# Banks for late transposed scores, tile-wise last expert results, and an earlier first comparison, in one fused layer kernel

## The chip, the core and the metric

The kernel runs on one core of a Trainium2 chip. The metric is the device time of one execution in microseconds (us). Engines are named as the profile names them: PE is TensorE, DVE is VectorE, ACT is ScalarE, POOL is GpSimd, SP is SyncE, which here only issues transfers.

## The reference

Four residual steps on x of shape (2, 1024, 128), each behind a layer norm: windowed attention, a mixture of experts, a small state-space layer, and the same mixture of experts again with the same weights. Cut to what matters:

```python
x = x + attn_a(layernorm(x))     # 16 heads of 8, each query sees keys within 64 positions
x = x + ffn(layernorm(x))        # W1, b1, W2, b2 of 8 experts
x = x + attn_b(layernorm(x))     # convolution, projection, scan over time
x = x + ffn(layernorm(x))        # the same router and expert weights again

def ffn(tokens):
    probs = softmax(tokens @ router_w.T); idx, p = argmax(probs), max(probs)
    # within an expert the tokens rank by falling p; those beyond a capacity of 320 go to expert 0
    final_e = where(rank_in_expert < capacity, idx, 0)
    return sum over e of where(final_e == e, relu(tokens @ W1[e] + b1[e]) @ W2[e] + b2[e], 0)
```

## The kernel before, in words

The order on each engine is written out by hand; semaphores join the engines. PSUM has eight banks.

**Attention.** There are 32 blocks of 64 queries. PE makes the scores of a block (`scores`, banks 0 to 3), DVE takes their negated maxima, POOL splits these into bf16 parts, PE turns them (`maxima_turn`, bank 7), DVE copies them to `mt`, and SP writes them by four small transfers for each pair of blocks into rows of `qs` (`maxima_rows`, L226). Then PE makes the scores a second time, transposed and with the maximum already subtracted (`scores_T`); each of its calls, two to a block, fills two banks, which ACT turns into probabilities (`probs`, L442). These transposed scores take banks 4, 5 and 6 in turn. `times_v(i)` (L925) multiplies the probabilities of a pair of blocks by the values into bank 7; ACT copies the result (`out_T`, L449), PE turns it back into the same bank (`out_back`, L939), and DVE divides by the sum (`out_norm`, L605 and L607). The step loop counts t from 0 to 34; scores run seven blocks ahead, so from t = 25 on there are none left to make. `times_v(i)` stands at t = 2i + 3. It needs the probabilities of blocks up to 2i + 2.

**Mixture of experts,** two times (f = 0 and 1). The top probability of each token is spread along a row (`prow`, 2048 tokens) by sixteen PE transposes into banks 0 to 3 (L1029); ACT copies chunks 0 and 2, DVE chunks 1 and 3 (L698). Then DVE compares the row with each token's probability in 32 steps, the first 16 with the first half of the row and the last 16 with the second half (`compare`, L711 to L715); PE counts with the result (`counts`, L1022), and between the counts works at expert 0, which takes all tokens (`expert0`, L1004 and L1013). The counts give each token a slot, POOL scatters the tokens to DRAM (L368), SP loads them back by expert (L266), and for each of experts 1 to 7 PE turns them (L1050), makes the hidden layer (L1060) and the result in three tiles of 128, 128 and 64 tokens (L1080). DVE adds the bias for the three tiles (L767), and POOL scatters each tile to DRAM by an indirect transfer (L373). When all are out, SP loads the sum back (L291).

Before, `w1` and `w2` hold two experts; SP loads each expert's two weight matrices (256 KB each) while the loop runs, in both mixtures (L254, L261). All zero fills of the DRAM buffers are issued behind the last maxima rows (L242).

```python
out = [bank[4 + (2 * u + r) % 3] for r in range(HALF)]      # scores_T, u = 2 b + c
if u >= 1:
    pe.wait_ge(exp_ok, 2 * u - 1)
```

Of the kernel before, what the change touches and what calls it, by code (L numbers as in the profile page):

```python
# [18 lines left out]
P = 128  # L19
NB, T, D = 2, 1024, 128  # L20
TOK = NB * T
NT = TOK // P
# [13 lines left out]
Q = 64  # L36
# [24 lines left out]
A_EPS = 1e-4  # L61

# [6 lines left out]
def build(nc, a):  # L69
    ctx = ExitStack()  # L70
    with ctx:
# [67 lines left out]
        w1, w2 = sb("w1", [D, 2, FF]), sb("w2", [P, 2, FC * D])  # L139
# [31 lines left out]
        w1_in, w2_in = ([sem(f"{n}_loaded{b}") for b in range(2)] for n in ("w1", "w2"))  # L171
# [10 lines left out]
        def _(sp):  # L182
# [52 lines left out]

            for i in range(NT):
# [4 lines left out]
            for f in range(2):  # L241
                sp.dma_start(ex_in[f][0:SLOTS, :], a["empty"]).then_inc(zeroed[f], 16)  # L242
                sp.dma_start(ex_out[f][0:TOK, :], a["zeros"]).then_inc(zeroed[f], 16)

            def experts(f):
                S = f_sems[f]

                def weights1(e):

                    if e == 2:  # L250
                        sp.wait_ge(S["h0"], FC * NCH)
                    elif e > 2:
                        sp.wait_ge(S["h"], FC * (e - 2))
                    sp.dma_start(w1[:, e % 2, :], a["W1"][e]).then_inc(w1_in[e % 2], 16)  # L254

                def weights2(e):
                    if e == 2:
                        sp.wait_ge(S["y0"], NCH)
                    elif e > 2:
                        sp.wait_ge(S["y"], e - 2)  # L260
                    sp.dma_start(w2[:, e % 2, :].rearrange("p (c d) -> p c d", c=FC), a["W2"][e].rearrange("(c p) d -> p c d", p=P)).then_inc(w2_in[e % 2], 16)  # L261
# [6 lines left out]
                if f == 1:  # L268
                    sp.wait_ge(f_sems[0]["y"], E - 1)
                for e in range(2):  # L270
                    weights1(e)
                    weights2(e)
# [3 lines left out]
                weights1(2)  # L276
                weights2(2)
                for e in range(1, E - 2):
                    weights1(e + 2)
                    if e + 3 < E:  # L280

                        sp.wait_ge(S["gt"], e)
                        sp.wait_ge(S["number"], e)
                        tokens(e + 3)
                    weights2(e + 2)
# [17 lines left out]
        def _(pool):  # L303
# [57 lines left out]
            def experts(f):  # L361
                S = f_sems[f]

                pool.wait_ge(zeroed[f], 16 * 2)
                for t in range(NT):
                    if t % TPB == 0:
                        pool.wait_ge(S["slot"], t // TPB + 1)
                    nc.gpsimd.indirect_dma_start(ex_in[f], bass.IndirectOffsetOnAxis(ap=slot_i[:, t:t + 1], axis=0), xn[:, t, :], None).then_inc(S["scattered"], 16)  # L368

                for e in range(1, E):  # L370
                    pool.wait_ge(S["yg"], e)
                    for j, (at, m) in enumerate(CAPT):
                        nc.gpsimd.indirect_dma_start(ex_out[f], bass.IndirectOffsetOnAxis(ap=number[0:m, e, j:j + 1], axis=0), yg[0:m, e % 2, j, :], None).then_inc(S[f"yg_out{e % 2}"], 16)  # L373
# [15 lines left out]
        def _(act):  # L389
# [41 lines left out]
            def probs(b):  # L431
# [3 lines left out]
                for c in range(2):  # L435
# [4 lines left out]
                    for r in range(HALF):  # L440
                        got = bank[4 + (2 * u + r) % 3][:, 0:2 * KEYS].rearrange("p (g k) -> p g k", g=2)
                        nc.scalar.activation(prT[:, b % RING, c, 2 * r:2 * (r + 1), cols], got[:, :, cols], ACT.Exp).then_inc(exp_ok, 1)  # L442

            def out_T(i):
# [4 lines left out]
                nc.scalar.copy(oT[:].rearrange("p g q -> p (g q)"), bank[7][:, 0:2 * P]).then_inc(oT_ok, 1)  # L449
# [81 lines left out]
        def _(dve):  # L531
# [69 lines left out]
            def out_norm(i):  # L601

                dve.wait_ge(o_back, i + 1)
                back = bank[7][:, 2 * P:].rearrange("p (n w) -> p n w", w=32)[:, :, 0:PAIR].rearrange("p n (m w) -> p n m w", m=2)
# [66 lines left out]
            def experts(f):  # L671
# [87 lines left out]
                for e in range(1, E):  # L759
# [59 lines left out]
        def _(pe):  # L819
# [80 lines left out]
            def scores_T(b, c):  # L900
# [11 lines left out]
            def times_v(i):  # L912
# [3 lines left out]
                if i > 0:  # L916
                    pe.wait_ge(on_ok, i)
                pe.wait_ge(mt_ok, min(i + 4, NT))
                pe.wait_ge(exp_ok, 4 * (keys[-1] + 1))
                for c in range(2):  # L920
                    for k in keys:
                        own = [q for q in (first, last) if q in window(k)]
                        at, s = P * c + Q * (own[0] - first), own[0] - k + 1
                        for g in range(4):
                            ins = mm(bank[7][32 * g:32 * g + PAIR, at:at + Q * len(own)], vv[:, k, c, g, :], prT[:, k % RING, c, g, Q * s:Q * (s + len(own))],  # L925
# [10 lines left out]
            def out_back(i):  # L936

                for c in range(2):
                    ins = tr(bank[7][:, P * (2 + c):P * (3 + c)], oT[:, c, :], ident[:])  # L939
# [53 lines left out]
            def experts(f):  # L993
                S = f_sems[f]
                def expert0(i):

                    c, k = i // FC, i % FC
                    if c < NCH:
                        if i == 0:
                            pe.wait_ge(S["lg"], 1)  # L1000
                            pe.wait_ge(w1_in[0], 16 * (E // 2 * f + 1))
# [3 lines left out]
                    if c > 0:  # L1005
                        c, t = c - 1, k
                        if t == 0:
                            pe.wait_ge(w2_in[0], 16 * (E // 2 * f + 1))
# [27 lines left out]
                pe.wait_ge(S["prow_v"], NCH // 2)  # L1036
                for u in range(NB * NT):
                    counts(u)
# [14 lines left out]
                def hidden_of(e):  # L1053
                    b = e % 2
                    pe.wait_ge(S["gT"], e)
                    pe.wait_ge(w1_in[b], 16 * (E // 2 * f + e // 2 + 1))
                    for k in range(FC):
                        if e >= 2:
                            pe.wait_ge(S["r"], FC * (e - 2) + k + 1)
                        mm(bank[2 + k][:, 0:CAP], w1[:, b, P * k:P * (k + 1)], xgT[:, b, :], start=True, stop=True).then_inc(S["h"], 1)  # L1060
# [5 lines left out]
                for e in range(1, E):  # L1066
# [5 lines left out]
                    pe.wait_ge(w2_in[b], 16 * (E // 2 * f + e // 2 + 1))  # L1072
# [3 lines left out]
                    elif e >= 3:  # L1076
                        pe.wait_ge(S["yg"], e - 2)
                    for j, (at, m) in enumerate(CAPT):
                        for k in range(FC):
                            ins = mm(bank[6 + b][0:m, D * j:D * (j + 1)], hT[:, b, k, at:at + m], w2[:, b, D * k:D * (k + 1)], start=k == 0, stop=k == FC - 1)  # L1080
                    ins.then_inc(S["y"], 1)
# [97 lines left out]
```

## Time and profile before

| what | us |
|---|---|
| median of 3 runs | 442.7 (441.87 to 442.99) |
| the profiled execution | 439.57 |
| its span, from the first to the last instruction | 437.8 |
| attention, until PE starts to project its result (L990) | 0 to 144.9 |
| first mixture, until the first sum is loaded back | to 267.9 |
| state-space layer with its norms and the router's | to 327.0 |
| second mixture | to 437.8 |

Busy shares of the span: PE 75%, DVE 52%, ACT 41%, POOL 28%. No engine is the bound throughout, so a change is read from its own stage: which wait ends last there.

### The profile page before, as it was taken

The numbers are of one execution on the slowest core, as the hardware profiler recorded it, in microseconds if no ns is written. First come the engines' busy times: TensorE is split into PE (matmuls) and PEld (weight loads), VectorE is DVE, ScalarE is ACT, GpSimd is POOL, SyncE is SP. The second block draws the span as 40 slices with busy tenths as digits, with TensorE's granted clock in tenths as the row PEclk, the third lists the DMA queues.
The fourth block names the chain that finished last, engine by engine and source line by source line (L and its number), as shares of the span: only waits on it lengthen the run. The fifth ranks groups of instructions, "written<-read, shape, count | busy, mean of one in ns | idle before, by whom it ended". The sixth has DMA issues, their size and how long they took to land.

```text
span 437.8 us, 10337 instructions
## 1 busy us (share of the span) xinstructions
PE 329.2 (75%) x4342; PEld 241.3 (55%) x4342; DVE 226.4 (52%) x638; ACT 178.4 (41%) x369; POOL 122.0 (28%) x147
## 2 busy tenths in 40 slices
PE   0765798888867787689999960680697689999940
PEld 0433466666645584467868750320684467777840
DVE  5369877777711617994171114238717993231112
ACT  4461167666774453013263311656252013264300
POOL 7321100000040230066214463600200066224460
PEclk9898579999998957589999995596556589999995
DMA  8999500120039300011235416000000011244316
GB/s 208 173 204 202 117 5 5 32 58 9 5 107 312 89 0 0 2 32 43 68 100 166 125 59 201 0 0 0 0 1 1 1 38 38 76 150 145 116 36 195
DMA packets 36446, 34.17 MB, mean 78 GB/s; under 512 B 6208, under 2 KB 31344, under 8 KB 36240
## 3 DMA queue, kind: packets, MB, share of 16 engines
q1 hardware_dynamic: 34032, 29.10, 25.5%
q0 software_dynamic: 2368, 4.41, 3.1%
q8 instruction: 34, 0.56, 0.5%
q14 instruction: 12, 0.10, 0.1%
HBM read 21.62 MB, written 9.86 MB: 72 GB/s over the span
## 4 chain that ended last, share of the span: by engine, by line
PE 51%; DVE 28%; ACT 9%; DMA 4%; issue 3%; POOL 2%; SPq 2%; POOLq 0%; DVEq 0%
PE psum L1080 7%; PE psum L1060 6%; PE psum L925 5%; PE psum L1013 5%; DVE stacks L713 5%; DVE stacks L711 4%; PE psum L871 4%; PE psum L1004 4%; ACT split L442 3%; DVE negm L590 3%; PE psum L884 3%; PE psum L838 3%; ACT xn L401 3%; PE psum L852 2%; PE psum L827 2%
## 5 line engine op out<-in xcount | busy, mean ns | idle before, releaser
L442 ACT ACTIVATE split<-psum 128x384 f32<-128x384 f32 (+1 forms) x128 | 54.1, 474 | 35.6 <-PE psum L884 35.5
L590 DVE TENSOR_REDUCE negm<-psum 128x4 f32<-128x768 f32 (+1 forms) x64 | 56.4, 918 | 15.6 <-PE psum L884 15.5
L373 POOL DMA_INDIRECT ex_out<-yg,number x42 | 39.4, 939 | 63.3 <-DVE yg L767 54.1
L368 POOL DMA_INDIRECT ex_in<-xn,slot_i x32 | 33.7, 1053 | 75.8 <-DVE slot_i L730 67.3
L474 ACT ACTIVATE stacks<-psum,b 128x512 f32<-128x512 f32 x32 | 22.0, 687 | 69.4 <-PE psum L1004 69.4
L871 PE MATMUL psum<-band,eye 64*64 64x256 bf16 x448 | 36.2, 311 | 15.8 <-ACT split L442 8.6
L827 PE MATMUL psum<-ident,xn 128*128 128x128 f32 x64 | 17.2, 422 | 38.9 <-ACT xn L401 38.9
L884 PE MATMUL psum<-stacks 64*64 64x192 bf16 (+1 forms) x1024 | 45.1, 262 | 0.2 <-issue 0.2
L491 ACT ACTIVATE stacks<-psum,b 128x320 f32<-128x320 f32 x56 | 29.5, 527 | 34.2 <-PE psum L1060 33.8
L1080 PE MATMUL psum<-w,stacks 128*128 128x128 f32 (+1 forms) x336 | 42.6, 280 | 0.0
L401 ACT ACTIVATE xn<-x,ln_shift,ln_rstd 128x128 f32<-128x128 f32 x64 | 26.3, 483 | 39.7 <-DVE ln_shift L555 39.5
L1004 PE MATMUL psum<-xT,w 128*128 128x512 f32 x64 | 40.8, 724 | 0.8 <-DVE lg L675 0.8
L1013 PEld LDWEIGHTS psum<-w,stacks 128*128 128x128 f32 x256 | 34.3, 200 | 12.8 <-issue 12.6
L1080 PEld LDWEIGHTS psum<-w,stacks 128*128 128x128 f32 (+1 forms) x336 | 38.1, 173 | 3.0 <-issue 0.3
L767 DVE TENSOR_TENSOR yg<-psum,b 128x128 f32<-128x128 f32 (+1 forms) x42 | 9.5, 282 | 57.5 <-PE psum L1080 57.5
L313 POOL TENSOR_TENSOR ln_rstd<-ln_var,ln_power 128x4 f32<-128x4 f32 x16 | 17.5, 1094 | 66.9 <-DVE ln_var L549 66.9
L827 PEld LDWEIGHTS psum<-ident,xn 128*128 128x128 f32 x64 | 11.9, 222 | 42.1 <-ACT xn L401 32.9
L1013 PE MATMUL psum<-w,stacks 128*128 128x128 f32 x256 | 34.5, 284 | 0.0
L1060 PE MATMUL psum<-xgT,w 128*128 128x320 f32 x112 | 33.4, 444 | 0.0
L884 PEld LDWEIGHTS psum<-stacks 64*64 64x64 bf16 x1024 | 31.6, 118 | 1.1 <-issue 0.4
L871 PEld LDWEIGHTS psum<-band,eye 64*64 64x64 bf16 x448 | 14.2, 111 | 31.5 <-DVE negm L590 12.1
L1022 PE MATMUL psum<-ohb,stacks 128*128 128x8 bf16 x512 | 20.2, 169 | 15.0 <-DVE stacks L715 11.8
(146 smaller groups left out, 497.0 us busy)
## 6 DMA issues: line engine op xcount, KB each, us to landing
w<-in_W SPq DMA_DIRECT2D x32, 256.0 KB, 3.1
stacks<-split SPq DMA_DIRECT2D x24, 128.0 KB, 4.2
stacks<-split SPq DMA_DIRECT2D x12, 256.0 KB, 6.7
ex_in<-in_empty SPq DMA_DIRECT2D x2, 1128.8 KB, 9.4
stacks<-ex_out SPq DMA_DIRECT2D x8, 256.0 KB, 3.7
xg<-ex_in SPq DMA_DIRECT2D x28, 64.5 KB, 2.1
x<-in_x SPq DMA_DIRECT2D x4, 256.0 KB, 3.4
stacks<-in_zero_row SPq DMA_DIRECT2D x2, 512.0 KB, 7.8
```

Of the source, the lines that this page charges most:

```text
L368: nc.gpsimd.indirect_dma_start(ex_in[f], bass.IndirectOffsetOnAxis(ap=slot_i[:, t:t + 1], axis=0), xn[:, t, :], None).then_inc(S["scattere ...
L373: nc.gpsimd.indirect_dma_start(ex_out[f], bass.IndirectOffsetOnAxis(ap=number[0:m, e, j:j + 1], axis=0), yg[0:m, e % 2, j, :], None).then_ ...
L401: ins = nc.scalar.activation(xn[:, t, 0:D], x[:, t, :], ACT.Identity, bias=lnmr[:, t:t + 1], scale=lrstd[:, t:t + 1])
L442: nc.scalar.activation(prT[:, b % RING, c, 2 * r:2 * (r + 1), cols], got[:, :, cols], ACT.Exp).then_inc(exp_ok, 1)
L590: V.tensor_reduce(negm[:, (b // 2) % 2, b % 2, :, 2 * c:2 * (c + 1)], psum[:, 2 * (u % 2):2 * (u % 2) + 2, 0:2 * KEYS].rearrange("p r (g k ...
L827: ins = tr(bank[c % 2][:, P * t:P * (t + 1)], xn[:, TPC * c + t, 0:D], ident[:])
L871: mm(to[:, :, 0:3:2, :], eye[Q * r:Q * (r + 1), :], band[Q * r:Q * (r + 1)], start=True, stop=False, skip_group_check=True)
L884: ins = mm(out[r][Q * m:Q * (m + 1), at:at + Q * len(keys)], fixed[own, j, Q * b:Q * (b + 1)], moving[own, j, Q * keys[0]:Q * (keys[-1] + ...
L1004: mm(bank[4 + k % 2], w1[:, 0, P * k:P * (k + 1)], xcols(c), start=True, stop=True).then_inc(S["h0"], 1)
L1013: ins = mm(bank[6 + c % 2][:, D * t:D * (t + 1)], hT[:, c % 2, k, P * t:P * (t + 1)], w2[:, 0, D * k:D * (k + 1)], start=k == 0, stop=k == ...
L1060: mm(bank[2 + k][:, 0:CAP], w1[:, b, P * k:P * (k + 1)], xgT[:, b, :], start=True, stop=True).then_inc(S["h"], 1)
L1080: ins = mm(bank[6 + b][0:m, D * j:D * (j + 1)], hT[:, b, k, at:at + m], w2[:, b, D * k:D * (k + 1)], start=k == 0, stop=k == FC - 1)
```

## The change

Five edits go together. (1) Transposed scores with a number n = 2u + r of 102 or more (from t = 25, c = 1 on) take banks 0 to 5 in turn, and `times_v` of odd i from 13 on uses bank 6 in place of 7. (2) For experts 6 and 7 PE signals each of the three tiles, and the second tile goes to bank 0 or 1; for all experts DVE signals each tile, and POOL waits for each. (3) DVE copies chunk 1, starts the comparisons with the first half, and copies chunk 3 after three of them. (4) `w1` and `w2` hold all eight experts; SP loads them once, one matrix behind each `maxima_rows(i)`, and the constants from i = 3 on, two at a time. (5) The zero fill for the second mixture waits until the first router result is copied.

```diff
+WIDE = 102
+SIX = 13
+def bank_T(n):
+    return 4 + n % 3 if n < WIDE else (n - WIDE) % 6
+def bank_V(i):
+    return 6 if i >= SIX and i % 2 else 7
+def bank_Y(e, j):
+    return e % 2 if e >= E - 2 and j == 1 else 6 + e % 2
...
             for i in range(NT):
                 maxima_rows(i)
-                if 6 <= i < 12:
-                    constants(3 * (i - 6), 3 * (i - 5))
+                if 3 <= i < 14:
+                    constants(2 * (i - 3), 2 * (i - 2))
+                if i % 2 == 1:
+                    weights1(i // 2)
+                else:
+                    weights2(i // 2)
...
+            zeros(0)
+            sp.wait_ge(f_sems[0]["lg"], 1)
+            zeros(1)
...
                 for e in range(1, E):
-                    pool.wait_ge(S["yg"], e)
                     for j, (at, m) in enumerate(CAPT):
+                        pool.wait_ge(S["yg"], len(CAPT) * (e - 1) + j + 1)
                         nc.gpsimd.indirect_dma_start(ex_out[f], ...
...
-                for c in range(1, NCH, 2):
+                def row_half(n):
+                    c = 2 * n + 1
                     dve.wait_ge(S["prow_t"], c + 1)
                     V.tensor_copy(prow[:, CH * c:CH * (c + 1)], bank[c]).then_inc(S["prow_v"], 1)
-                dve.wait_ge(S["prow"], NCH // 2)
-                dve.wait_ge(S["prow_v"], NCH // 2)
+                row_half(0)
+                dve.wait_ge(S["prow"], 1)
+                dve.wait_ge(S["prow_v"], 1)
...
                 for u in range(NB * NT):
+                    if u == NT:
+                        dve.wait_ge(S["prow"], 2)
+                        dve.wait_ge(S["prow_v"], 2)
                     compare(u)
+                    if u == 2:
+                        row_half(1)
...
-                    dve.wait_ge(S["y"], e)
...
                     for j, (at, m) in enumerate(CAPT):
-                        ins = V.tensor_tensor(yg[0:m, b, j, :], bank[6 + b][0:m, D * j:D * (j + 1)], b2[0:m, D * e:D * (e + 1)], ALU.add)
-                    ins.then_inc(S["yg"], 1)
+                        dve.wait_ge(S["y"], len(CAPT) * (e - 1) + j + 1)
+                        V.tensor_tensor(yg[0:m, b, j, :], bank[bank_Y(e, j)][0:m, D * j:D * (j + 1)], b2[0:m, D * e:D * (e + 1)], ALU.add).then_inc(S["yg"], 1)
...
-                if u >= 1:
-                    pe.wait_ge(exp_ok, 2 * u - 1)
-                out = [bank[4 + (2 * u + r) % 3] for r in range(HALF)]
+                for n in (2 * u, 2 * u + 1):
+                    if before_T(n) is not None:
+                        pe.wait_ge(exp_ok, before_T(n) + 1)
+                    elif n >= WIDE and n % 2 == 0:
+                        pe.wait_ge(neg_ok, 2 * NBLK - 1 + (n - WIDE) // 2)
+                out = [bank[bank_T(2 * u + r)] for r in range(HALF)]
...
-                if i > 0:
-                    pe.wait_ge(on_ok, i)
+                if before_V(i) is not None:
+                    pe.wait_ge(on_ok, before_V(i) + 1)
+                elif i > 0:
+                    pe.wait_ge(exp_ok, WIDE)
...
                     for j, (at, m) in enumerate(CAPT):
+                        if e >= E - 2 and j == 2:
+                            pe.wait_ge(S["yg"], len(CAPT) * (e - 1) + 1)
```

PE at t = 25 and 26, before: two transposed scores, `times_v(11)`, and the next transposed scores. In brackets stand the semaphores that a row waits for; `probs_T` counts ACT's activations, `negmax` DVE's maxima, `on` the outputs that DVE has divided.

```order
L871 MATMUL psum<-band,eye 64x2x2x64 [waits probs_T,maxima_in1]
L871 MATMUL psum<-band,eye 64x2x2x64 x3
L884 MATMUL psum<-stacks 64x192 x8
L871 MATMUL psum<-band,eye 64x2x2x64 [waits probs_T]
L871 MATMUL psum<-band,eye 64x2x2x64 x3
L884 MATMUL psum<-stacks 64x192 x8
L925 MATMUL psum<-split,vv 18x64 [waits probs_T,negmax_T,on]
```

The same place of PE in the changed kernel (its line numbers differ):

```order
L896 MATMUL psum<-band,eye 64x2x2x64 [waits probs_T,maxima_in1]
L896 MATMUL psum<-band,eye 64x2x2x64 x3
L909 MATMUL psum<-stacks 64x192 x8
L896 MATMUL psum<-band,eye 64x2x2x64 [waits negmax]
L896 MATMUL psum<-band,eye 64x2x2x64 x3
L909 MATMUL psum<-stacks 64x192 x8
L955 MATMUL psum<-split,vv 18x64 [waits probs_T,negmax_T,on]
```

No instruction has moved; the second pair of transposed scores now waits for maxima that DVE took long before, and not for ACT.

DVE at the start of the comparisons in the first mixture, before (`stacks` holds the row and the comparisons, `prow_t` counts PE's transposed chunks):

```order
L698 COPY stacks<-psum 128x512 [waits prow_t_0] x2
L713 TENSOR_SCALAR stacks<-stacks,r_prob 128x896 [waits prow_v_0,prow_0]
L715 SCALAR_TENSOR_TENSOR stacks<-stacks,r_prob,earlier 128x128
L711 TENSOR_SCALAR stacks<-stacks,r_prob 128x128
L713 TENSOR_SCALAR stacks<-stacks,r_prob 128x768
```

The same place of DVE in the changed kernel:

```order
L717 COPY stacks<-psum 128x512 [waits prow_t_0]
L734 TENSOR_SCALAR stacks<-stacks,r_prob 128x896 [waits prow_v_0,prow_0]
L736 SCALAR_TENSOR_TENSOR stacks<-stacks,r_prob,earlier 128x128
L732 TENSOR_SCALAR stacks<-stacks,r_prob 128x128
L734 TENSOR_SCALAR stacks<-stacks,r_prob 128x768
L736 SCALAR_TENSOR_TENSOR stacks<-stacks,r_prob,earlier 128x128
L732 TENSOR_SCALAR stacks<-stacks,r_prob 128x256
L734 TENSOR_SCALAR stacks<-stacks,r_prob 128x640
L736 SCALAR_TENSOR_TENSOR stacks<-stacks,r_prob,earlier 128x128
L717 COPY stacks<-psum 128x512 [waits prow_t_0]
```

The second copy has moved behind three comparisons.

## Rows read from the trace of the kernel before

**Rows 1.** The page: the span, and the chain that ended last by engine.
```profile
span 437.8 us, 10337 instructions
...
PE 51%; DVE 28%; ACT 9%; DMA 4%; issue 3%; POOL 2%; SPq 2%; POOLq 0%; DVEq 0%
```
**Rows 2.** Stretches of attention: busy PE, PEld, DVE, ACT, POOL, granted clock, DMA, GB/s.
```profile
60.00:80.00 20.00, 17.79 (x595) 13.33 (x585) 13.88 (x24) 14.13 (x34) 1.25 (x6) 1.00 0.05 12
...
118.00:131.00 13.00, 9.13 (x270) 6.25 (x270) 3.35 (x10) 9.80 (x23) 5.24 (x4) 1.00 0.27 91
131.00:135.50 4.50, 4.23 (x90) 3.16 (x90) 0.00 (x0) 2.21 (x7) 0.00 (x0) 0.62 1.00 353
```
**Rows 3.** Timeline of PE late in attention: start, length, what, idle before and its releaser.
```profile
120.89 0.30 PE L871 MATMUL psum<-band,eye 64*64 64x256 bf16 x4 [0.58 <-ACT split L442]
...
121.28 1.51 PE L925 MATMUL psum<-split,vv 128*18 128x64 f32 x64
...
126.48 1.52 PE L925 MATMUL psum<-split,vv 128*18 128x64 f32 x64
...
131.60 2.74 PE L925 MATMUL psum<-split,vv 128*18 128x64 f32 x64
...
137.82 0.74 PE L925 MATMUL psum<-split,vv 128*18 128x64 f32 x23
...
141.43 1.29 PE L925 MATMUL psum<-split,vv 128*18 128x64 f32 x48 [0.74 <-DVE on L607]
```
**Rows 4.** Timeline of ACT in the same stretch.
```profile
119.19 0.87 ACT L442 ACTIVATE split<-psum 128x384 f32<-128x384 f32 x2 [0.27 <-PE psum L884]
...
122.87 0.37 ACT L449 COPY oT<-psum 128x256 f32<-128x256 f32 x1 [0.59 <-PE psum L925]
...
124.39 0.87 ACT L442 ACTIVATE split<-psum 128x384 f32<-128x384 f32 x2 [0.27 <-PE psum L884]
...
139.82 0.37 ACT L449 COPY oT<-psum 128x256 f32<-128x256 f32 x1 [1.22 <-PE psum L925]
```
**Rows 5.** Timeline of DVE's row copies, both mixtures, and a stretch as in rows 2.
```profile
168.63 0.69 DVE L698 COPY stacks<-psum 128x512 f32<-128x512 f32 x1 [2.06 <-PE psum L1029]
...
169.88 0.69 DVE L698 COPY stacks<-psum 128x512 f32<-128x512 f32 x1 [0.56 <-PE psum L1029]
...
333.43 0.69 DVE L698 COPY stacks<-psum 128x512 f32<-128x512 f32 x1 [0.84 <-PE psum L1029]
...
172.00:176.00 4.00, 2.33 (x39) 1.39 (x35) 4.00 (x13) 0.69 (x1) 0.00 (x0) 1.00 0.00 0
```
**Rows 6.** Timelines of the last experts (second mixture, one first-mixture row), and the page's additions.
```profile
413.16 0.68 DVE L767 TENSOR_TENSOR yg<-psum,b 128x128 f32<-128x128 f32 x3 [4.96 <-PE psum L1080]
...
414.11 0.96 POOL L373 DMA_INDIRECT ex_out<-yg,number  x1 [2.34 <-DVE yg L767]
...
415.31 5.96 PE L1080 MATMUL psum<-w,stacks 128*128 128x128 f32 x48
...
416.64 0.90 POOL L373 DMA_INDIRECT ex_out<-yg,number  x1 [0.31 <-issue]
...
419.27 0.96 POOL L373 DMA_INDIRECT ex_out<-yg,number  x1 [1.73 <-DVE yg L767]
...
256.41 0.96 POOL L373 DMA_INDIRECT ex_out<-yg,number  x1 [1.72 <-DVE yg L767]
...
L767 DVE TENSOR_TENSOR yg<-psum,b 128x128 f32<-128x128 f32 (+1 forms) x42 | 9.5, 282 | 57.5 <-PE psum L1080 57.5
```
**Rows 7.** Transfers: weights on the page; maxima rows in chain and timeline; who needs them.
```profile
w<-in_W SPq DMA_DIRECT2D x32, 256.0 KB, 3.1
...
51.90 1.69 DMA stacks<-mt
...
80.59 2.69 SPq L226 DMA_DIRECT2D stacks<-mt  x4
...
87.03 0.30 PE L871 MATMUL psum<-band,eye 64*64 64x256 bf16 x4 [0.41 <-ACT split L442]
```

More of the change, by code:

```diff
@@ L61, with before_T, before_V @@
 A_EPS = 1e-4
+WIDE = 102
+SIX = 13
+def bank_T(n):
+    return 4 + n % 3 if n < WIDE else (n - WIDE) % 6
+def before_T(n):
+    return max((m for m in range(n) if bank_T(m) == bank_T(n)), default=None)
+def bank_V(i):
+    return 6 if i >= SIX and i % 2 else 7
+def before_V(i):
+    return max((j for j in range(i) if bank_V(j) == bank_V(i)), default=None)
+def bank_Y(e, j):
+    return e % 2 if e >= E - 2 and j == 1 else 6 + e % 2
 def window(b):
@@ L170, in build @@
             for f in range(2)]
-        w1_in, w2_in = ([sem(f"{n}_loaded{b}") for b in range(2)] for n in ("w1", "w2"))
+        w_in = [sem("expert0_loaded"), sem("experts_loaded")]
         returned = [sem(f"experts_returned{c}") for c in range(NCH)]
@@ L234, in constants, with weights1, weights2, zeros @@
                     sp.dma_start(dst[:], src).then_inc(consts, 16)
+            def weights1(e):
+                sp.dma_start(w1[:, e, :], a["W1"][e]).then_inc(w_in[min(e, 1)], 16)
+            def weights2(e):
+                sp.dma_start(w2[:, e, :].rearrange("p (c d) -> p c d", c=FC), a["W2"][e].rearrange("(c p) d -> p c d", p=P)).then_inc(w_in[min(e, 1)], 16)
             for i in range(NT):
                 maxima_rows(i)
-                if 6 <= i < 12:
-                    constants(3 * (i - 6), 3 * (i - 5))
-            for f in range(2):
+                if 3 <= i < 14:
[4 more added lines that the diff above has]
+                    weights2(i // 2)
+            def zeros(f):
                 sp.dma_start(ex_in[f][0:SLOTS, :], a["empty"]).then_inc(zeroed[f], 16)
                 sp.dma_start(ex_out[f][0:TOK, :], a["zeros"]).then_inc(zeroed[f], 16)
+            zeros(0)
+            sp.wait_ge(f_sems[0]["lg"], 1)
+            zeros(1)
             def experts(f):
                 S = f_sems[f]
[L248 to L261, printed above, removed]
                 def tokens(e):
@@ L275, in experts @@
                     tokens(e)
[L276 to L285, printed above, removed]
+                for e in range(4, E):
+                    sp.wait_ge(S["gt"], e - 3)
+                    sp.wait_ge(S["number"], e - 3)
+                    tokens(e)
                 sp.wait_ge(S["x0"], 1)
@@ L448, in out_T @@
                     act.wait_ge(o_back, i)
-                nc.scalar.copy(oT[:].rearrange("p g q -> p (g q)"), bank[7][:, 0:2 * P]).then_inc(oT_ok, 1)
+                nc.scalar.copy(oT[:].rearrange("p g q -> p (g q)"), bank[bank_V(i)][:, 0:2 * P]).then_inc(oT_ok, 1)
             act.wait_ge(v_ok, NCH)
@@ L603, in out_norm @@
                 dve.wait_ge(o_back, i + 1)
-                back = bank[7][:, 2 * P:].rearrange("p (n w) -> p n w", w=32)[:, :, 0:PAIR].rearrange("p n (m w) -> p n m w", m=2)
+                if i > 0:
+                    dve.wait_ge(on_ok, i)
+                back = bank[bank_V(i)][:, 2 * P:].rearrange("p (n w) -> p n w", w=32)[:, :, 0:PAIR].rearrange("p n (m w) -> p n m w", m=2)
                 V.reciprocal(rden[:], back[:, :, :, DH]).then_inc(rden_ok, 1)
@@ L924, in times_v @@
                         for g in range(4):
-                            ins = mm(bank[7][32 * g:32 * g + PAIR, at:at + Q * len(own)], vv[:, k, c, g, :], prT[:, k % RING, c, g, Q * s:Q * (s + len(own))],
+                            ins = mm(bank[bank_V(i)][32 * g:32 * g + PAIR, at:at + Q * len(own)], vv[:, k, c, g, :], prT[:, k % RING, c, g, Q * s:Q * (s + len(own))],
                                      start=k == keys[0], stop=k == keys[-1], skip_group_check=True)
@@ L938, in out_back @@
                 for c in range(2):
-                    ins = tr(bank[7][:, P * (2 + c):P * (3 + c)], oT[:, c, :], ident[:])
+                    ins = tr(bank[bank_V(i)][:, P * (2 + c):P * (3 + c)], oT[:, c, :], ident[:])
                 ins.then_inc(o_back, 1)
@@ L1059, in hidden_of @@
                             pe.wait_ge(S["r"], FC * (e - 2) + k + 1)
-                        mm(bank[2 + k][:, 0:CAP], w1[:, b, P * k:P * (k + 1)], xgT[:, b, :], start=True, stop=True).then_inc(S["h"], 1)
+                        mm(bank[2 + k][:, 0:CAP], w1[:, e, P * k:P * (k + 1)], xgT[:, b, :], start=True, stop=True).then_inc(S["h"], 1)
                 tokens_T(1)
```

27 lines of the change are left out of this document (12 added, 15 removed).

## The prediction, made before the changed kernel was run

> **What bounds the kernel now.** First I read the page's head and its chain: PE holds 51% of the chain that ended last and DVE 28%, in a span of 437.8 us [rows 1]; so the bound changes from stage to stage. Then I read the stretches and the timelines at the three places that the edits touch, and there looked only at the idle time in front of an instruction and at what ended it.
>
> Late in attention PE is not full: from 60 to 80 us it was busy 17.79 of 20 us, from 118 to 131 us only 9.13 of 13 us [rows 2]. The reason stands in the brackets: transposed scores wait for ACT to empty a bank (0.58 us before the one at 120.89), and `times_v`, queued behind them on PE, starts late [rows 3]. It needs the probabilities of block 2i + 2 alone, which for `times_v(11)` ACT had finished by 119.19 + 0.87 = 120.06 [rows 4]; it started at 121.28 [rows 3]. So PE's own order, held by three banks, sets the period.
>
> At the start of the comparisons DVE is the bound: once they run it is busy 4.00 of 4 us, and before them it idles 0.56 us (first mixture) and 0.84 us (second) between its two row copies, waiting for PE's last transposes [rows 5].
>
> At the end of each mixture POOL is the bound: its scatters follow each other at (416.64 - 414.11) / 2 = 1.26 us, except for one gap of 1.73 us (1.72 in the first mixture) before expert 6's first, in which it waits for DVE, and DVE for all three tiles [rows 6].
>
> **The change, part by part.** *Late banks.* With six banks the transposed scores of a pair no longer wait for ACT, and the loop closes over `times_v`, ACT's copy and the two pairs of activations of block 2i + 2: 1.52 for `times_v` [rows 3], 0.08 to the copy (121.28 + 1.51 to 122.87), 0.37 for it, 2 x 0.87 for the activations with no gap between them [rows 4], and 0.07 for the signal back, for which I take the first gap again: 3.8 us a period. Before, `times_v(11)` to `(15)` start at 121.28, 126.48, 131.60, 137.82 and 141.43 [rows 3]: periods of 5.20, 5.12, 6.22 and 3.61. The first start gains the 0.58 us of the wait in front of it; then 5.20 - 3.8 = 1.4, 5.12 - 3.8 = 1.3 and 6.22 - 3.8 = 2.4. The last, `times_v(15)`, waited 0.74 us for DVE's division [rows 3], which shared bank 7; with bank 6 it doesn't. Sum: 0.6 + 1.4 + 1.3 + 2.4 + 0.7 = **6.4 us**. Within this, `times_v(13)` took 2.74 us where its neighbours take 1.5 [rows 3], because the granted clock fell to a mean of 0.62 between 131 and 135.5 us, toward 1.2 GHz from 2.4, after the stretch in which PE was busy 0.70 of the time; in the stretch in which it was busy 0.89 of the time the clock stayed at 1.00 [rows 2]. The shorter period packs the same PE work into less time (9.13 of 13 us times 5.2 / 3.8 is an estimate of 0.96), so I count the fall as gone. If it stays, this part gives 6.4 - (2.74 - 1.52) = 5.2 us. Upward: between 137.82 and ACT's copy at 139.82 lie 2.0 us against 1.6 at `times_v(11)` [rows 3, 4]; if that goes as well, 6.8 us.
>
> The Trainium skill ("TensorE: Matmul & The Clock Gate", Part 1) says that throttled is the engine's default and activity lifts it. By that rule the part gives 6.4 us, and by a clock that fell whatever PE did, 5.2; the rows on the two stretches agree with the rule.
>
> *First comparison.* DVE copies chunk 1 and starts, since chunk 0, transposed ahead of it, is copied by ACT beside it. The second copy (0.69 us) is only moved behind three comparisons; what goes is the idle time between the copies: 0.56 + 0.84 = **1.4 us** [rows 5]. PE still waits for both of ACT's copies before its first count, which runs beside the first comparisons. If the count came late, DVE's fifth comparison would wait for it, so the lower end is 0. After the comparisons PE works off expert 0, and all that follows moves with it.
>
> *Tile-wise last results.* The three additions of an expert take 0.68 us, one takes 0.28 [rows 6]. POOL may start expert 5 after the first: 0.68 - 0.28 = 0.40 us earlier. Expert 6's first tile is a third of the way through 24 of PE's 48 matmuls from 415.31: 5.96 / 48 x 8 = 1.0 us, then 0.28 for the addition and the 0.27 us that now lie between the additions and POOL (413.16 + 0.68 to 414.11), so it is ready at 416.9. POOL, moved up, is free for it at 414.11 - 0.40 + 3 x 1.26 = 417.5. So its scatters run without a gap: 1.73 - 0.30 = 1.43 and 1.72 - 0.30 = 1.42 us go, where 0.30 is the usual pause [rows 6]. With 2 x 0.40 that is **3.65 us**. PE's new wait before the third tile is for an addition that ends at 416.6, before the second tile does (417.3), so it costs nothing; without that cover it would be 0.28 us on PE, which POOL's queue hides. The waits that POOL gains have no row; 0 to 0.1 us each, over the nine scatters in the chain, puts the lower end at 3.65 - 2 x 0.9 = 1.85. I take 0, since a pause of 0.30 us between scatters is there already.
>
> *Weights and zeros.* Of 32 loads [rows 7] 16 fall away, and the tokens' loads no longer stand between them in SP's queue; PE's expert loop waited for neither, so this gains 0. SP now issues one matrix behind each four maxima rows: 2.69 / 4 = 0.67 us of its queue; with the rows and two constants that is 7 issues or 4.7 us in a period of about 5.5, so the next rows aren't held. The rows themselves may be: a 256 KB load takes 3.1 us to land, the last of four rows 1.69 us [rows 7]. Issued at 80.59, the rows of pair 7 are there by 80.59 + 2.69 - 0.63 + 1.69 = 84.3, and are needed at 87.03, by block 13: 2.7 us of cover [rows 7]. A load issued ahead of these rows lands before the last of them is issued or little later, so I take 0; a load that held up the rows at the very start, where PE waits for them, costs up to 0.67. The second zero fill waits on SP for the first router result; behind it in the queue stand only the token loads, due after the scatters, and no transfers run beside it: 0.
>
> Sum: 6.4 + 1.4 + 3.65 = 11.45 us off a span of 437.8. That execution took 439.57 us, the median of the runs is 442.7, which is 3.1 above; I take the same microseconds off the median: 442.7 - 11.45 = **431.2 us**.
>
> **The rivals.** *The clock still falls late in attention.* For it: what lowered it isn't shown to be PE's idle time alone. Against: the two stretches of rows 2. Time: 431.2 + 1.2 = 432.4.
>
> *One of the large terms comes by half or not at all.* Either ACT and PE still hand over with gaps, so that the late period falls only half way from 5.2 to 3.8 (half of 6.4 is 3.2), or POOL's scatters slow down and its 3.65 is lost. For it: both sums stack gaps of under 0.1 us. Against: ACT's row at 122.87 shows how short they are. Time: about 431.2 + 3.4 = 434.6.
>
> *The weights hold up the maxima rows, slower than before.* If each set of rows waits for the load in front of it, it is late by 3.1 + 0.67 = 3.77 us; beyond the cover of 2.7 that is 1.07 us in each of about 13 pairs, 13.9 us, against a gain of 11.45: 442.7 + 2.4 = 445.1. It decides once the delay is over 2.7 + 11.45 / 13 = 3.6 us. Against it: PE's only waits for rows are at the start, though constants are loaded between the rows before.
>
> A rule of the Trainium skill speaks for this one ("DMA: Bandwidth & Descriptors", Queues, rings and completion order): each DMA engine takes the descriptors of a ring in order, so rows issued behind a load on the same queue stand behind it. No row of before has a 256 KB load just ahead of maxima rows.
>
> *It does nothing:* each gap reappears one wait further on, and the time stays at 442.7.
>
> **How the numbers follow.** Chances: the forecast 0.60, the clock 0.18, a term missing 0.16, held rows 0.03, nothing 0.03. 0.3% of 442.7 is 1.3 us, about what a measurement of this kernel can tell from no change. The first three cases are faster: 0.94; nothing: 0.03; held rows: 0.03. The forecast's own range is 430 to 432.4, from the 0.4 us of the hole upward and the start of the rows downward. The range to hold eight times in ten goes from 429 to 435.5: low by the 0.4 and some overlap not counted, high to the missing term with one more microsecond.
>
> **What would show it.** In the changed kernel's trace: `times_v(11)` to `(14)` about 3.8 us apart, without the 2.74; no idle time before `times_v(15)`; DVE going from its first row copy into comparisons; POOL's last nine scatters at 1.26 us with no gap; maxima rows awaited only near 51 to 54 us. Wrong would make it: waits for `mt` rows at odd blocks through attention, scatters at more than 1.26 us, or PE at 1.2 GHz through expert 0, which no edit touches but which runs right behind the comparisons.

## The result, and the profile after

The changed kernel took 438.13 us (median of 20 runs, 433.54 to 442.89), the kernel before 441.75 (20 runs, 438.39 to 443.50). The ratio is **0.9895, with an interval of 0.987 to 0.9921**: about 4.6 us faster, where 11.45 us and a time of 431.2 (429.0 to 435.5) had been forecast. The ratio leaves out five of the changed kernel's twenty executions, which were more than 1.5% above its fastest; by the medians the gain is 3.6 us. The profiled execution took 438.60 us.

The page's head and chain answer to [rows 1]; the columns are the same.

```profile
span 436.8 us, 10375 instructions
...
PE 51%; DVE 25%; ACT 8%; issue 5%; DMA 5%; POOL 3%; SPq 2%; POOLq 0%; DVEq 0%
```

Three numbers moved that the prediction had no place for. "Issue", time in which an engine waits for nothing that the profile shows, went from 3% to 5%. There are 38 more instructions. And the first maxima on DVE, before which no edit does anything, come at 39.16 us against 37.07: PE rose to 2.4 GHz one chunk later in the projections. That differs from run to run (36.16 to 39.16 us in these two profiles and the fourteen below), so stages are compared by their lengths from here on, not by their times of day.

The timeline of PE late in attention answers to [rows 3]: `times_v(10)` to `(15)`, one of the weight loads (PEld) of `times_v(14)`, and the start of the transposes behind attention (L955 and L1009 are L925 and L979 of before moved down).

```profile
120.63 1.52 PE L955 MATMUL psum<-split,vv 128*18 128x64 f32 x64
125.28 1.52 PE L955 MATMUL psum<-split,vv 128*18 128x64 f32 x64
129.41 1.52 PE L955 MATMUL psum<-split,vv 128*18 128x64 f32 x64
133.31 1.51 PE L955 MATMUL psum<-split,vv 128*18 128x64 f32 x64 [0.29 <-ACT split L457]
...
137.18 0.09 PEld L955 LDWEIGHTS psum<-split,vv 128*18 128x18 f32 x1 [0.69 <-DVE on L624]
141.80 2.77 PE L955 MATMUL psum<-split,vv 128*18 128x64 f32 x64 [5.14 <-issue]
145.66 1.60 PE L955 MATMUL psum<-split,vv 128*18 128x64 f32 x48
...
148.04 1.04 PE L1009 MATMUL psum<-ident,on 128*128 128x128 f32 x8
```

`times_v(11)` follows `(10)` by 4.65 us; the two periods behind it, forecast at 3.8, are 4.13 and 3.90, and `times_v(13)` takes 1.51, not 2.74. At 137.18 PE loads the first weights of `times_v(14)`, so every wait in front of it is over, and then it stands still until 141.80, "issue". It comes back at half clock (2.77). From `times_v(10)` to `(13)` the late banks had earned 3.0 us (12.68 in place of 15.68, as before `(10)` starts at 115.92); to `(15)` 0.5 is left (25.03 in place of 25.51).

What ran then shows in SP's queue, by its timeline,

```profile
131.62 0.58 SPq L279 DMA_DIRECT2D ex_in<-in_empty  x1
132.24 0.59 SPq L280 DMA_DIRECT2D ex_out<-in_zeros  x1
```

and in the view of the transfers in the 8.5 us around the hole, from 130.5 to 139 us (all packets; each queue with kind, packets, MB and share; issues with their KB and the time to landing):

```profile
DMA packets 235, 2.47 MB, mean 291 GB/s; under 512 B 59, under 2 KB 59, under 8 KB 187
q1 hardware_dynamic: 235, 2.47, 80.5%
...
ex_in<-in_empty SPq DMA_DIRECT2D x1, 1128.8 KB, 7.3
ex_out<-in_zeros SPq DMA_DIRECT2D x1, 9.3
```

All 235 packets are of that one queue, SP's; none belongs to the queue that the page calls "instruction" (34 packets, 0.56 MB in the whole run, so 16 KB each). From 62 us on such a packet comes every 3.6 to 5.6 us in the rest of attention; here, in slices of half a microsecond, they stand at 120.5, 126.0, 130.0, then 139.0. PE starts again 2.6 us after that one (139.17).

At the comparisons (answering to [rows 5]) DVE goes from the first row copy into comparisons, and the second copy lies among them, as forecast:

```profile
173.18 0.69 DVE L717 COPY stacks<-psum 128x512 f32<-128x512 f32 x1 [2.06 <-PE psum L1058]
173.98 0.69 DVE L734 TENSOR_SCALAR stacks<-stacks,r_prob 128x896 bf16<-128x896 f32 x1
...
176.82 0.69 DVE L717 COPY stacks<-psum 128x512 f32<-128x512 f32 x1
```

At the end of the mixtures ([rows 6]) POOL's gap of 1.73 us before expert 6 is a pause of 0.30:

```profile
414.73 0.96 POOL L388 DMA_INDIRECT ex_out<-yg,number  x1 [2.35 <-DVE yg L793]
...
417.26 0.90 POOL L388 DMA_INDIRECT ex_out<-yg,number  x1 [0.30 <-issue]
418.47 0.96 POOL L388 DMA_INDIRECT ex_out<-yg,number  x1 [0.30 <-issue]
419.73 0.96 POOL L388 DMA_INDIRECT ex_out<-yg,number  x1 [0.30 <-DVE yg L793]
```

From the first maxima to the transposes behind attention it takes 148.04 - 39.16 = 108.88 us, before 143.49 - 37.07 = 106.42: in this execution attention got 2.5 us longer. The rows of before for this length:

```profile
37.07 3.95 DVE L590 TENSOR_REDUCE negm<-psum 128x4 f32<-128x512 f32 x5
...
143.49 1.04 PE L979 MATMUL psum<-ident,on 128*128 128x128 f32 x8
```

So there were two questions: what stops PE at 137, and why had the middle of attention, `times_v(0)` to `(10)`, grown from 54.9 to 58.2 us?

### The profile page after: what moved, and what is told of

The parts are those of the page before. It is cut to its first block, busy times and chain, and to the rows that moved or that the text cites. A ratio compares the mean times of both kernels' runs of the same rounds, so it can differ in the third digit from the quotient of the medians.

```text
span 436.8 us, 10375 instructions
## 1 busy us (share of the span) xinstructions
PE 328.3 (75%) x4342; PEld 241.9 (55%) x4342; DVE 227.3 (52%) x638; ACT 177.6 (41%) x369; POOL 122.0 (28%) x147
## 4 chain that ended last, share of the span: by engine, by line
PE 51%; DVE 25%; ACT 8%; issue 5%; DMA 5%; POOL 3%; SPq 2%; POOLq 0%; DVEq 0%
PE psum L1111 9%; PE psum L1090 7%; PE psum L955 6%; DVE stacks L734 5%; PE psum L896 4%; DVE negm L605 3%; PE psum L909 3%; DVE stacks L732 3%; PE psum L1034 3%; PE psum L1042 3%; PE psum L863 3%; ACT split L457 3%; PE psum L877 3%; ACT xn L416 3%; PE psum L852 2%
## 5 line engine op out<-in xcount | busy, mean ns | idle before, releaser
L605 DVE TENSOR_REDUCE negm<-psum 128x4 f32<-128x768 f32 (+1 forms) x64 | 56.4, 919 | 17.3 <-PE psum L909 16.8
```

What stands on the lines that cost most here:

```text
L605: V.tensor_reduce(negm[:, (b // 2) % 2, b % 2, :, 2 * c:2 * (c + 1)], psum[:, 2 * (u % 2):2 * (u % 2) + 2, 0:2 * KEYS].rearrange("p r (g k ...
```

## The experiments

All ratios are to the kernel before, run on the same chip.

### Each edit alone

Theory 1: the transfers that were moved into attention eat the gain. Theory 2: the terms were too large. Four kernels apply to the kernel before the edits (1); (3); (2); and (4) with (5), of the diff shown above, unchanged.

> The kernel before with the six late banks alone; loads, fills, comparisons and last additions as before. Theory 1 (the moved transfers eat the gain): this edit earns most of its term, 5 to 6.4 us, and times_v(11) to (15) stand about 3.8 us apart without a hole. Theory 2 (the term itself was too large): 2 to 3.5 us, with the late period still near 4.5.

**0.9952 (0.9917 to 0.9987), 2.1 us faster.** The time is theory 2's, the late period is not: `times_v(11)`, `(12)` and `(13)` come 4.27 and 3.91 us apart. The hole is there as well, though loads and fills are where they were before (the 4.32 counts from the matmul ahead; the weight load of `times_v(14)` that had passed all waits stands at 133.26, so PE stood still for 3.7 us, and for 4.5 in the changed kernel):

```profile
60.16 1.29 PE L959 MATMUL psum<-split,vv 128*18 128x128 f32 x48
...
116.57 1.52 PE L959 MATMUL psum<-split,vv 128*18 128x64 f32 x64
...
129.39 1.52 PE L959 MATMUL psum<-split,vv 128*18 128x64 f32 x64
137.06 2.76 PE L959 MATMUL psum<-split,vv 128*18 128x64 f32 x64 [4.32 <-issue]
```

And `times_v(0)` to `(10)` takes 116.57 - 60.16 = 56.4 us. No transfer is new there, and in this stretch the edit leaves all banks as they were.

> The kernel before with the early first comparison alone. Theory 1: 1.4 us less (0.56 + 0.84). Theory 2: half of it or nothing, because in the first mixture the tokens' loads then come later than PE wants them: 0.3 to 0.8 us.

**1.0045 (1.0003 to 1.0086), 2.0 us slower.** Neither theory. Not all of it need lie at the comparisons: in its profile attention, which the edit doesn't touch, takes 109.7 us in place of 106.4, with a hole of 3.32 us in `times_v(14)`. On the comparisons see below.

> The kernel before with the tile-wise last results alone. Theory 1: 3.65 us less, and POOL's last nine scatters of each mixture at 1.26 us without a gap. Theory 2: 1.9 us, POOL still pausing or its scatters longer.

**0.9915 (0.9882 to 0.9947), 3.75 us faster**: theory 1. POOL's last scatters follow at 1.26 us.

> The kernel before with only the loads moved: 16 weight loads behind maxima rows in place of 32, the first zero fill behind the last rows, the second behind the first router result. Theory 1 (the transfers hold up what PE is fed by, and PE stands still in attention with nothing to wait for): 3 to 6 us slower than before, with holes on PE that no engine's result ends. Theory 2 (they cost nothing, the other terms were too large): within 1 us of before.

**0.9954 (0.992 to 0.9988), 2.0 us faster**: neither theory. The loads between the maxima rows did no harm (`times_v(0)` to `(10)` in 54.4 us). Here a single fill stands late in attention, where before there are two and four weight loads. Where the 2.0 us come from its profile doesn't show: attention takes 107.3 us there, 0.9 more than before. There still is a hole, within `times_v(14)`:

```profile
135.17 0.74 PE L940 MATMUL psum<-split,vv 128*18 128x64 f32 x23
137.17 1.42 PE L940 MATMUL psum<-split,vv 128*18 128x128 f32 x41 [1.26 <-issue]
```

The kernel before has a short one at the same place; this row follows the 23 matmuls at 137.82 in [rows 3]:

```profile
138.73 1.05 PE L925 MATMUL psum<-split,vv 128*18 128x128 f32 x41 [0.17 <-issue]
```

The four sum to 5.9 us, near the 4.6 of all together. Theory 1 as stated falls (moving the loads helps), but a new form of it appears. The hole is in every profile with a fill in attention, and it stands at one place of PE's program: behind 23 matmuls of `times_v(14)` in the four profiles without the late banks (1.26 and 3.32 us, and 0.17 in two, that of before among them), and in front of its first matmul with them, where more instructions lie ahead. That is how a boundary in the code would behave. The new theory: PE's next 16 KB of instructions are queued behind the fill. Before, PE came to that place so late that its code had mostly arrived. The four profiles bear this out: where the clock fell in `times_v(13)` (2.74 and 2.77 us) the period to `(14)` is 6.2 us and the hole 0.17, where it did not (1.51 twice) the period is 4.7 and the hole 1.26 and 3.32.

### The fill and the waits

The second suspicion came from the instruction count. `scores_T` now waits two times on the probabilities, once for each bank, where the first wait is implied by the second. Two edits, on the changed kernel:

```diff
-            zeros(0)
             sp.wait_ge(f_sems[0]["lg"], 1)
-            zeros(1)
+            zeros(0)
...
             experts(0)
+            zeros(1)
             experts(1)
```

```diff
-                for n in (2 * u, 2 * u + 1):
-                    if before_T(n) is not None:
-                        pe.wait_ge(exp_ok, before_T(n) + 1)
-                    elif n >= WIDE and n % 2 == 0:
+                held = [before_T(n) + 1 for n in (2 * u, 2 * u + 1) if before_T(n) is not None]
+                if held:
+                    pe.wait_ge(exp_ok, max(held))
+                elif 2 * u >= WIDE:
...
```

> The changed kernel, but the first zero fill is issued behind the first router result and the second between the two mixtures, so that no fill runs in attention. Theory 1 (PE's instruction fetch is queued behind the fill, and times_v(14) waits for its code): the hole of 3.6 to 4.3 us in front of times_v(14) goes, times_v(13) to (14) come within 4.2 us of each other, and the time falls by 3 to 4.5 us against the changed kernel, to a ratio of about 0.980 to the kernel before. Theory 2 (the late end is held by the banks or by the clock): the hole stays and the time moves by less than 1 us, ratio 0.99.

> The changed kernel with one wait on the probabilities in front of each pair of transposed scores (the later of the two) where it has two. Theory 1 (each additional wait costs PE time where it is the bound): times_v(0) to (10) take 54.4 us as in the kernels without the late banks, where the late banks alone took 56.4, and the time falls by about 2 us, ratio 0.985. Theory 2 (the second wait costs nothing, the longer periods come from the loads or from chance): no change, ratio 0.99.

> Both edits: no fill in attention and one wait. Theory 1: the two gains add, 5 to 6.5 us below the changed kernel, ratio 0.975 to the kernel before, and the full 6.4 us of the late banks is there. Theory 2: ratio 0.985 to 0.99.

| ratio to before | fill in attention | fill behind the first router result |
|---|---|---|
| two waits | 0.9895 (0.987 to 0.9921) | 0.9811 (0.9759 to 0.9863) |
| one wait | 0.9895 (0.984 to 0.9949) | 0.9721 (0.9661 to 0.9781) |

The fill: theory 1. Without it PE has no hole, `times_v(14)` follows `(13)` by 4.11 us, and the stretch from 130.5 to 139 us has two instruction packets where the changed kernel had none. The timeline of PE:

```profile
131.23 1.51 PE L955 MATMUL psum<-split,vv 128*18 128x64 f32 x64 [0.29 <-ACT split L457]
135.34 1.52 PE L955 MATMUL psum<-split,vv 128*18 128x64 f32 x64 [0.76 <-ACT split L457]
```

and the queues in that stretch:

```profile
q1 hardware_dynamic: 120, 0.21, 7.1%
q8 instruction: 2, 0.03, 1.5%
```

The single wait moved nothing in the time by itself: theory 2 there, though an interval of 0.984 to 0.9949 leaves room for the 2 us of theory 1. In the stretch that it was meant for, theory 1 holds: the page shows 10330 instructions, 45 fewer, and `times_v(0)` to `(10)` takes 117.26 - 62.90 = 54.4 us in place of 58.2. Then PE runs into a hole, again behind 23 matmuls:

```profile
133.94 0.74 PE L955 MATMUL psum<-split,vv 128*18 128x64 f32 x23 [0.65 <-ACT split L457]
137.82 1.89 PE L955 MATMUL psum<-split,vv 128*18 128x128 f32 x41 [3.14 <-issue]
...
143.90 1.04 PE L1009 MATMUL psum<-ident,on 128*128 128x128 f32 x8
```

45 instructions back from matmul 24, at two instructions for each matmul (a weight load and a product), is matmul 1 or 2: the place moves with the number of instructions ahead of it, as a code boundary does. The hole didn't take what PE saved ahead of it: from the first maxima (39.16 us, as in the changed kernel) to the transposes behind attention it is 143.90 - 39.16 = 104.7 us, 4.1 less than the changed kernel's 108.88. In this profile the gain is lost behind attention, where the stretch from the row's transposes to the tokens' takes 51.76 and 51.58 us in the two mixtures in place of 50.28 and 50.09, with a fall of PE's clock in each (below), and the state-space layer takes longer. Why it goes there isn't shown. With the fill gone as well the single wait gives 2.9 us in attention (139.76 - 36.91 = 102.85 us there with two waits, 99.9 with one) and some 4 by the ratios, where the intervals overlap.

> The kernel before with the fills moved in the same way (behind the first router result, and between the mixtures). Theory 1: PE reaches times_v(14) so late that its code is there or almost there (the hole was 0.17, 0.17, 1.26 and 3.32 us in four profiles without the late banks), so 0.5 to 2 us are gained at most, ratio 0.996 to 0.999. Theory 2: the fill never mattered, ratio 1.000.

**0.9939 (0.9899 to 0.998), 2.7 us faster**, theory 1 with a somewhat larger size: the fills did cost the kernel before something. Its profile doesn't show where; attention takes 106.6 us there, and 106.4 before. Its `times_v(13)` and `(14)` run at half clock (2.77 and 2.68) with no hole at all:

```profile
132.73 2.77 PE L929 MATMUL psum<-split,vv 128*18 128x64 f32 x64
138.70 2.68 PE L929 MATMUL psum<-split,vv 128*18 128x64 f32 x64
...
145.27 1.04 PE L983 MATMUL psum<-ident,on 128*128 128x128 f32 x8
```

### The late banks freed, and the early comparison

> The kernel before with its fills moved out of attention, and the late banks with one wait: no other edit. Theory 1 (the term of the late banks was right, the waits and the fill took it back): 6.4 us less than the kernel before with the fills moved (0.9939), so a ratio of about 0.979, and from the first maxima to the transposes behind attention 99.9 us where that kernel took 106.6. Theory 2 (the late banks are worth the 2 us that they showed alone): ratio 0.989.

**0.9786 (0.9738 to 0.9835): theory 1**, 6.8 us below the kernel before with its fills moved (by the two intervals 4.0 to 9.6). Its rows, to be read against [rows 3]:

```profile
115.43 1.51 PE L963 MATMUL psum<-split,vv 128*18 128x64 f32 x64
120.08 1.52 PE L963 MATMUL psum<-split,vv 128*18 128x64 f32 x64
124.20 1.52 PE L963 MATMUL psum<-split,vv 128*18 128x64 f32 x64 [0.42 <-ACT split L473]
128.10 1.69 PE L963 MATMUL psum<-split,vv 128*18 128x64 f32 x64 [0.39 <-ACT split L473]
132.17 1.51 PE L963 MATMUL psum<-split,vv 128*18 128x64 f32 x64 [0.65 <-ACT split L473]
...
136.60 1.04 PE L1017 MATMUL psum<-ident,on 128*128 128x128 f32 x8
```

Attention from the first maxima on takes 136.60 - 37.13 = 99.5 us, against 145.27 - 38.64 = 106.6 there: 7.2 us.

> No fill in attention, one wait, and the comparisons as before (both halves of the row first). From the transposes of the probability row to those of the first tokens it took 50.17 to 51.05 us in ten mixtures without the early comparison; with it 49.92 to 50.28 in six and 51.57 to 51.77 in four, where PE's clock fell a second time among the comparisons. Theory 1 (the early comparison earns 0.5 us or loses 1 us, nothing on the mean): 50.2 to 51.0 in both mixtures, no second fall, and the time within 1 us of the version with it, ratio 0.972. Theory 2 (it is worth its 1.4 us): 1.4 us above that version, ratio 0.975.

> No fill in attention and one wait, once more, beside the version without the early comparison. Both theories on the waits and the fill: ratio 0.972 again. On the early comparison, theory 1: the other version within 1 us of this one; theory 2: 1.4 us above it.

The version without the early comparison (edit (3) taken back, both halves of the row first) came to **0.9669 (0.9638 to 0.9701)**, that with it to **0.9711 (0.9667 to 0.9755)**: not 1.4 us above but, if anything, below. With the 2.0 us lost above, the term does not show in the time. From the row's transposes to the tokens' it took 50.77 and 50.59 us without it, 51.91 and 51.59 with it.

> No fill in attention, one wait, and the 14 weight loads of experts 1 to 7 issued when attention has ended in place of behind maxima rows. Theory 1 (loads in attention cost PE small holes, 0.45 us in one profile): times_v(0) to (10) in 54.4 in place of 55.0 us, and 0.5 to 1 us less. Theory 2 (the loads only move the trouble: PE's code is then held behind them after attention): a hole there, and 1 to 3 us more.

Here the early comparison is in, and the loads move:

```diff
-                if i % 2 == 1:
-                    weights1(i // 2)
-                else:
-                    weights2(i // 2)
+                if i == 0:
+                    weights2(0)
+                elif i == 1:
+                    weights1(0)
...
+            sp.wait_ge(on_ok, NT)
+            for e in range(1, E):
+                weights1(e)
+                weights2(e)
             sp.wait_ge(f_sems[0]["lg"], 1)
```

**0.9684 (0.9639 to 0.973)**, no hole, `times_v(0)` to `(10)` in 54.5 us. The interval overlaps that of the same version with loads in attention (0.9711), so nothing is decided; theory 2 falls.

> The version with no fill and no late loads in attention, one wait and the early comparison, once more, beside the same without the early comparison. From the row's transposes to the tokens' either 49.9 to 50.3 us (no second fall of the clock) or 51.5 to 52.0 (with one), in each mixture; ratio 0.966 to 0.972.

> The same without the early comparison. Theory 1 (the early comparison is given back by second falls of the clock): 50.2 to 51.1 us from the row's transposes to the tokens' in both mixtures, no second fall, and a time within 1 us of the version with it or below. Theory 2 (the early comparison is worth 1.4 us): 1.4 us above it.

**0.9687 (0.9637 to 0.9738)** with the early comparison, **0.9692 (0.9638 to 0.9745)** without: no difference in time, as theory 1 has it, but the intervals are too wide to tell 0 from 1.4 us here. Theory 1's reason did not show in this pair, whose profiles have no second fall: 50.28 and 50.07 us with, 50.77 and 50.57 without, so 1.0 us less with it.

Over all sixteen profiles, with two mixtures each, the stretch from the row's transposes to the tokens' has a mean of 50.71 us without the early comparison (sixteen mixtures, 50.17 to 51.06) and 50.72 with it: ten at 49.92 to 50.29 (mean 50.13) and six at 51.57 to 51.91. In the six, PE falls toward 1.2 GHz a second time: from 30 to 34 us behind the transposes the granted clock has a mean of 0.57 to 0.64, and of 1.00 in the other 26 mixtures, all sixteen without the early comparison among them. In the two stretches here, from 29 to 34 us behind the transposes, it stands after the busy times of the five engines. First the second mixture of the early comparison alone:

```profile
363.00:368.00 5.00, 4.39 (x35) 3.30 (x36) 2.89 (x9) 0.69 (x1) 2.62 (x2) 0.66 0.12 40
```

and then that of the changed kernel, which was spared:

```profile
361.00:366.00 5.00, 4.40 (x45) 3.44 (x46) 4.34 (x17) 1.37 (x2) 2.61 (x2) 1.00 0.14 43
```

With the fill out of attention and one wait, taking out the early comparison, the late loads, or both comes to the same best time: 427.3 to 427.6 us in four measurements, 3.1 to 3.3% below the kernel before and some 2% below the changed kernel.

## Why the prediction was wrong

**What bounds the kernel: right**, as far as it goes; attention, comparisons and the last scatters were each bound as read.

**Late banks, 6.4 us: the mechanism right, the sum wrong by what it left out.** Alone it gave 2.1 us; freed of the two things below it gave 6.8 (7.2 in the profile), against a forecast of 6.4 (5.2 to 6.8). The three periods taken at 3.8 are 4.12, 3.90 and 4.07. The clock's fall in `times_v(13)` is in none of the eleven profiles with the late banks. But it was no fixed cost: it is in three of the five without them (2.74 to 2.77 us), and in the other two (1.51 us, no fall) the hole in `times_v(14)` stands in its place, so the 1.2 us counted for it were partly luck. At `times_v(14)` PE stood still and came back at half clock (2.77 us in place of 1.51). The rule drawn on there, that throttled is the default and activity lifts it (the Trainium skill, "TensorE: Matmul & The Clock Gate", Part 1), agrees with that row.

What failed is the step "the loop closes over `times_v`, ACT's copy and the two pairs of activations". PE also needs, by all that the runs show, its code. With a fill under way the packet that seems to carry `times_v(14)` comes 8.9 us after the one before it, and PE, early now, waits: 3.7 to 4.5 us, and then works at half clock. Without the fill the changed kernel's attention is 6.0 us shorter in the profiles (108.88 to 102.85), and its time falls by 0.0084 of before, 3.7 us. The row for it stood in [rows 3], the 23 matmuls that break off, but as 0.17 us of "issue" it looked like nothing: the cost was hidden behind PE's own lateness.

The second thing left out: the added waits were looked for late in attention alone, but the loop over two banks puts a second wait in front of every pair of transposed scores from the start. There PE is the bound ([rows 2]: 17.79 of 20 us), and ten pairs of blocks took 56.4 to 58.2 us in place of 54.4 to 54.9. The Trainium skill ("Perfetto Trace Analysis", Identifying Dependency Chains) says that an instruction which waits on several engines may have separate instructions with the additional conditions put ahead of it. Here both waits are on one engine's count, and the 45 instructions that go with the second wait agree. Over some 40 of these waits the late banks alone lost 2.0 us, 0.5 of it in two small holes, so about 0.04 each (an estimate); the changed kernel has more holes in this stretch (below).

**First comparison, 1.4 us: wrong.** The idle time went as forecast: counted from the row's transposes, DVE's later comparisons come 4.55 - 3.90 = 0.65 us earlier than before in the changed kernel's first mixture, and 1.89 - 0.95 = 0.94 in the second. The step that failed is "all that follows moves with it": the stretch to the tokens is no shorter on the mean. Ten mixtures are 0.6 us shorter (50.13 in place of 50.71), but in six of sixteen PE's clock falls once more, and they are 1.0 us longer. The prediction named the risk ("PE at 1.2 GHz through expert 0"), with no term for it.

**Tile-wise, 3.65 us: right.** 3.75 measured alone (2.3 to 5.2); in that profile each mixture is 1.7 to 1.8 us shorter from expert 1's first product to the loads of the returned rows.

**Weights and zeros, 0: mis-sized, on the good side.** Alone they gave 2.0 us (0.5 to 3.5). Here one of two fills and four loads left the end of attention, and the kernel before gained 2.7 us when both its fills left; that this is the cause is argued, as no stage of the two profiles shows a gain of that size. "No transfers run beside it" looked only at the second fill's new place, not at what the fills did to PE at the old one.

**The rivals.** The maxima rows weren't held up: PE waits for them only at the start, as before (1.42 us before the row at 53.14, 1.45 in the kernel before). So no run shows the rule on descriptors taken in order ("DMA: Bandwidth & Descriptors" of the Trainium skill, Queues, rings and completion order) at work on the rows; nor does it explain the hole, as the fill's packets are on q1 and the instruction packets on q8. "A term comes by half or not at all" came nearest in time (434.6), with another cause.

**The starting point**: 442.7 was the median of three runs, 441.75 that of twenty; from there the same sum would have said 430.3.

## What to carry to other kernels

Look for a place where an engine breaks off within a run of equal instructions with "issue" behind it, however short: it may be where code arrives, and an engine that is made earlier may wait there. Keep transfers of a megabyte away from the stretch in which an engine works through a long straight program. And when a wait is split in two by a loop, put the later one alone, above all on the engine that is the bound.

## What the runs showed of the hardware that was not expected

- Packets of 16 KB that the profile marks as instructions come 3.6 to 5.6 us apart in the changed kernel's attention from 62 us on, but for the 8.9 us under the fill. In all seven profiles with a fill in attention PE went on, behind the hole at `times_v(14)` (0.17 to 4.5 us), 2.2 to 2.6 us after the start of such a packet. That the queue's packets are PE's, and that the fill delays them, is inferred from these times, from the place that moved with the number of instructions, and from the fill's removal; no row names an engine for a packet.
- The same may cause the smaller holes between the weight loads: `times_v(4)` of the changed kernel stops for 0.81 us until 88.21, 2.6 us after a packet at 85.66.

```profile
86.78 0.62 PE L955 MATMUL psum<-split,vv 128*18 128x128 f32 x16
88.21 0.31 PE L955 MATMUL psum<-split,vv 128*18 128x64 f32 x8 [0.81 <-issue]
```

- PE's clock rises one chunk of the projections earlier or later from run to run, and the first maxima move with it by up to 3 us; what makes it fall a second time among the comparisons stays open. No run here separates PE's idle time from DVE's pace there.
